# A narrow cross-attention: the mask moved into spare contraction rows, one score a step, the row maximum split without VectorE, twelve of sixteen low halves on GpSimd

**Profiler page.** How to read it: one execution, slowest core, us unless ns; L and a number is a source line. 1 busy time by engine, 2 the same in 40 slices (tenths; PEclk the granted TensorE clock), 3 DMA queues, 4 the chain that set the end, 5 groups by cost and what they waited for, 6 DMA issues and landing times. The chain is left out here.

```text
span 1650.4 us, 22727 instructions
## 1 busy us (share of the span) xinstructions
PE 1561.6 (95%) x7405; PEld 1157.6 (70%) x7405; DVE 1009.6 (61%) x2097; ACT 888.5 (54%) x1625; POOL 377.8 (23%) x320
## 2 busy tenths in 40 slices
PE   7999999999999988998889999897999999999997
PEld 5878777778784443487466666785777877778774
DVE  3036776766775872275378884672357677676773
ACT  4235666555664440265138886462466667666661
POOL 0001111111112340054126664451011011110131
PEclk9999999999999999999999999998999999999999
DMA  9431222111165008162282210555321122211130
GB/s 317 127 115 58 84 76 80 59 47 67 51 255 196 25 20 304 66 202 95 90 162 32 34 23 15 201 172 210 109 85 52 56 83 76 67 48 56 51 126 14
DMA packets 82008, 165.39 MB, mean 100 GB/s; under 512 B 6752, under 2 KB 48864, under 8 KB 72464
## 3 DMA queue, kind: packets, MB, share of 16 engines
q1 hardware_dynamic: 81936, 164.50, 30.9%
HBM read 141.93 MB, written 17.04 MB: 96 GB/s over the span
## 5 line engine op out<-in xcount | busy, mean ns | idle before, releaser
L2609 POOL TENSOR_TENSOR L2x_p_lo<-L2x_e_t,L2x_p_hi 128x512 fp32r<-128x512 f32 x80 | 105.2, 1326 | 63.1 <-ACT L2x_p_hi L2795 62.3
L1386 DVE TENSOR_TENSOR L3x_k_lo<-bank,L3x_k_hi 128x512 fp32r<-128x512 f32 x128 | 86.0, 687 | 52.4 <-ACT L3x_k_hi L1278 52.0
L734 DVE TENSOR_TENSOR L0x_k_lo<-bank,L0x_k_hi 128x512 fp32r<-128x512 f32 x128 | 85.2, 686 | 53.6 <-ACT L0x_k_hi L636 53.6
L963 POOL TENSOR_TENSOR L3x_v_lo<-L3x_v_raw,L3x_v_hi 128x512 fp32r<-128x512 f32 x32 | 40.5, 1299 | 301.5 <-ACT L3x_v_hi L1269 301.5
L359 POOL TENSOR_TENSOR L0x_v_lo<-L0x_v_raw,L0x_v_hi 128x512 fp32r<-128x512 f32 x32 | 40.6, 1306 | 297.0 <-ACT L0x_v_hi L627 297.0
L636 ACT ACTIVATE L0x_k_hi<-bank 128x512 fp32r<-128x512 f32 x128 | 73.9, 598 | 51.2 <-PE bank L509 50.6
L2838 DVE CUSTOM_DVE_ANT_0 L2x_junk<-bank,L2x_mask 128x512 f32<-128x512 f32 x128 | 85.2, 688 | 19.7 <-PE bank L2695 10.0
L1278 ACT ACTIVATE L3x_k_hi<-bank 128x512 fp32r<-128x512 f32 x128 | 74.1, 605 | 41.7 <-PE bank L1128 41.4
L723 DVE CUSTOM_DVE_ANT_0 L0x_s<-bank,L0x_mask 128x512 f32<-128x512 f32 x128 | 80.8, 687 | 3.9 <-PE bank L432 2.0
L1375 DVE CUSTOM_DVE_ANT_0 L3x_s<-bank,L3x_mask 128x512 f32<-128x512 f32 x128 | 80.8, 687 | 3.9 <-PE bank L1026 1.7
L630 ACT ACTIVATE L0x_s<-L0x_s,L0x_neg_max 128x2048 f32<-128x2048 f32 x32 | 64.3, 2008 | 30.1 <-DVE L0x_neg_max L727 30.1
(11 more groups left out here) (650 smaller groups left out, 4443.6 us busy)
## 6 DMA issues: line engine op xcount, KB each, us to landing
L0x_w_q<-in_L0x_kq SPq DMA_DIRECT2D x8, 1024.0 KB, 5.5
L0x_values<-L0x_v_raw SPq DMA_DIRECT2D x32, 256.0 KB, 2.2
L0x_w_o<-in_L0x_o SPq DMA_DIRECT2D x8, 1024.0 KB, 4.8
L0x_v_raw<-L0x_values SPq DMA_DIRECT2D x8, 1024.0 KB, 4.8
L1a_w_o<-in_L1a_o SPq DMA_DIRECT2D x8, 1024.0 KB, 6.7
L2a_w_o<-in_L2a_o SPq DMA_DIRECT2D x8, 1024.0 KB, 7.5
L3x_w_q<-in_L3x_kq SPq DMA_DIRECT2D x8, 1024.0 KB, 5.4
L3x_w_o<-in_L3x_o SPq DMA_DIRECT2D x8, 1024.0 KB, 4.7
```

The costliest lines, as they stand in the source:

```text
L734: dve.tensor_tensor(p_lo[:, kt % 4, :], ring_bank(kt)[:], bits(p_hi[:, kt % 4, :]), ALU.subtract).then_inc(p_ready, 1)
L1386: dve.tensor_tensor(p_lo[:, kt % 4, :], ring_bank(kt)[:], bits(p_hi[:, kt % 4, :]), ALU.subtract).then_inc(p_ready, 1)
L2609: pool.tensor_tensor(p_lo[:, t % 8, :], e_of(t), bits(p_hi[:, t % 8, :]), ALU.subtract).then_inc(low_pool, 1)
```

**Old kernel.**

| | before |
|---|---|
| median of 3 runs | 1648.43 us (1646.08 to 1650.54) |
| the profiled execution, its own time | 1652.2 us |
| its span, from first to last instruction | 1650.4 us |
| busy in the span: PE / PEld / DVE / ACT / POOL | 95% / 70% / 61% / 54% / 23% |
| granted TensorE clock, mean | 0.992 |
| stage L2x in it | 805.9 to 1029.3 us |

**Reference program.**

```python
query = (x @ w_q.T).reshape(..., 8, 4, 128, 16);  key = value-side: (ctx @ w_k.T), (ctx @ w_v.T), 8 heads of 16
scores = einsum('bghnd,bgsd->bghns', query, key) / 16 ** 0.5
scores = where(mask, scores, finfo.min)            # the mask drops the last context rows
attention = softmax(scores);  out = einsum('bghns,bgsd->bghnd', attention, value)
return out.reshape(128, 512) @ w_out.T
```

**Change tried.**

1. **Mask in spare rows.** Rows 64 to 127 of the stacked keys now hold the mask of 64 query rows, and the same rows of `q_st` an identity. A group's 512 query columns are reordered so that the first 256 are query rows 0 to 63 of all four heads and the last 256 rows 64 to 127; the first half is multiplied with a second stack of keys (`k_first`, which carries mask rows 0 to 63), the second half with `k_st` (mask rows 64 to 127). The turned score is two matmuls of 256 columns in place of two of 512.
2. **Maximum split without DVE's diagonal and ACT's rounding.** DVE reduces twice (rounded and not), POOL subtracts the two on 128 x 4, PE stacks queries and maxima with two matmuls (`stack_queries`), DVE multiplies with a 0/1 pattern into `q_st` (`keep_queries`). Each group's `part_max` has its own buffer.
3. **One score a step.** From step 11 of group 0 on, each step holds one score, of a chunk that is 21 steps on (`scores_at`, `LEAD = 5`). Group 1's scores keep the old pattern.
4. **Who splits.** POOL makes twelve low halves a group, DVE four (tiles 2, 6, 10, 15); for tiles 2 and 6 DVE also does ACT's rounding.
5. **Stage start and loads.** POOL blanks two more key stacks, ACT and DVE copy the mask into the stacks, DVE makes the mask before the layer norm. `k_first` is loaded for each group where `q_st` was. In `latent_attention` (stages L1a and L2a) the first two 1 MB loads of `w_o` are issued at the stage's own start, ahead of `following(sp)`, and no longer by the stage before.

```diff
-    POOL_TILES = (0, 1, 2, 4, 5, 6, 8, 9, 10, 14)
+    DVE_TILES = (2, 6, 10, 15)
+    DVE_ROUNDS = (2, 6)
+    LEAD = 5
...
-        chunks_at = lambda j: [n for n in range(16) if n * 11 // 16 == j]
+
+        def scores_at(t):
+            second = [(1, n) for n in range(16) if n * 11 // 16 == t]
+            u = t + LEAD + 16
+            return second + ([divmod(u, 16)] if 32 <= u < NG * 16 else [])
...
+                def keep_max_low(g):
+                    rows = max_rows[g % 2]
+                    pool.wait_ge(max_ready, g * 2 + 2)
+                    pool.tensor_tensor(rows[:, 48 + HG:48 + 2 * HG], neg_max[:], bits(rows[:, 48:48 + HG]),
+                                       ALU.subtract).then_inc(max_low, 1)
...
                 for t in range(NG * KT):
+                    if t % KT == 10 and t // KT + 1 < NG:
+                        keep_max_low(t // KT + 1)
                     if by_pool(t):
...
-                def spread_max(g):
-                    pe.wait_ge(diag_ready, g + 1)
-                    pe.matmul(core.bank[4][:], core.ones[:], diag[:].rearrange("p h q -> p (h q)"),
-                              start=True, stop=True).then_inc(m_ready, 1)
+                def stack_queries(g):
+                    pe.wait_ge(max_low, g + 1)
+                    if g >= 2:
+                        pe.wait_ge(o_kept, g - 1)
+                    pe.matmul(out_bank(g)[:], ident_r[:], q_sc[g % 2][:], start=True, stop=False)
+                    pe.matmul(out_bank(g)[:], max_rows[g % 2][:], idents[:], start=False, stop=True).then_inc(m_ready, 1)
...
-                    keys = slice(j * P, (j + 1) * P)
-                    pe.matmul(st_bank(t)[:], k_st[g % 3][:, keys], q_st[g % 2][:], start=True, stop=False)
-                    pe.matmul(st_bank(t)[:], mask_sb[:, keys], idents[:], start=False, stop=True).then_inc(st_ready, 1)
+                    for a, k in enumerate((k_first[g % 2], k_st[g % 3])):
+                        half = slice(a * 256, (a + 1) * 256)
+                        mm = pe.matmul(st_bank(t)[:, half], k[:, j * P:(j + 1) * P], q_st[g % 2][:, half],
+                                       start=True, stop=True)
+                    mm.then_inc(st_ready, 1)
...
-                        for n in chunks_at(j):
-                            score(g + 1, n)
-                        if j == 13:
-                            spread_max(g + 1)
+                    for of, n in scores_at(t):
+                        score(of, n)
+                    if g + 1 < NG and j == 13:
+                        stack_queries(g + 1)
...
+                def keep_queries(g):
+                    dve.wait_ge(m_ready, g + 1)
+                    dve.tensor_tensor(by_half(q_st[g % 2][0:64, :]), by_head(out_bank(g)[0:64, :]), by_head(heads_sb[:]),
+                                      ALU.mult).then_inc(m_kept, 1)
...
-                        dve.wait_ge(hi_ready, t + 1)
+                        if by_act(t):
+                            dve.wait_ge(hi_ready, rounded(t))
+                        else:
+                            dve.wait_ge(exp_done, t + 1)
+                            if t >= 8:
+                                dve.wait_ge(pv_done, t - 7)
+                            dve.tensor_copy(p_hi[:, t % 8, :], e_of(t)).then_inc(round_dve, 1)
+                            dve.wait_ge(round_dve, t + 1 - rounded(t))
...
+                    if t == 2:
+                        dve.wait_ge(stacks_blank, 2)
+                        copy_mask(2)
                     if g + 1 < NG and j == 15:
                         keep_v(g + 1)
...
-                sp.dma_start(w_o[b][:], a["o"][b]).then_inc(o_in[b], 16)
...
+                for b in range(2):
+                    sp.dma_start(w_o[b][:], a["o"][b]).then_inc(o_in[b], 16)
                 following(sp)
```

More of the change, by code:

```diff
@@ L189, in vector @@
                           ALU.mult).then_inc(self.xn_ready, 1)
+        if meanwhile is not None:
+            meanwhile()
         dve.wait_ge(self.turned, 1)
@@ L2522, in narrow_cross_attention @@
         idents = st.sb("idents", [P, HG * P], F32R)
+        ident_r = st.sb("ident_r", [P, P], F32R)
+        max_rows = [st.sb(f"max_rows{b}", [P, P], F32R) for b in range(2)]
         k_hi = st.sb("k_hi", [P, SK], F32R)
@@ L2529, in narrow_cross_attention @@
         k_st = [st.sb(f"k_st{b}", [P, SK], F32R) for b in range(2)]
+        k_first = [st.sb(f"k_first{b}", [P, SK], F32R) for b in range(2)]
         q_st = [st.sb(f"q_st{b}", [P, HG * P], F32R) for b in range(2)]
@@ L2532, in narrow_cross_attention @@
         junk = st.sb("junk", [P, 2, 512])
-        part_max = st.sb("part_max", [P, HG, NC])
+        part_max = [st.sb(f"part_max{b}", [P, HG, NC]) for b in range(2)]
         neg_max = st.sb("neg_max", [P, HG])
-        diag = st.sb("diag", [P, HG, P])
         o_st = [st.sb(f"o_st{b}", [VW, HG * P]) for b in range(2)]
@@ L2557, in narrow_cross_attention @@
         k_in = [st.sem(f"k_in{b}") for b in range(3)]
+        k_first_in = [st.sem(f"k_first_in{b}") for b in range(2)]
+        keys_blank = st.sem("keys_blank")
+        mask_moved = st.sem("mask_moved")
+        mask_copied = st.sem("mask_copied")
         q_sc_in = [st.sem(f"q_sc_in{b}") for b in range(2)]
-        q_st_in = [st.sem(f"q_st_in{b}") for b in range(2)]
         v_kept = st.sem("v_kept")
@@ L2596, in _ @@
                 for b in range(2):
-                    pool.memset(bits(k_st[b][:]), 1.0 / 32)
-                    pool.memset(bits(q_st[b][:]), 0.0)
+                    pool.memset(bits(k_st[b][:]), 1.0).then_inc(keys_blank, 1)
+                for b in range(2):
+                    pool.memset(bits(k_first[b][:]), 1.0).then_inc(keys_blank, 1)
+                for b in range(2):
+                    pool.memset(bits(max_rows[b][:, 0:48]), 0.0)
+                    pool.memset(bits(max_rows[b][:, 48 + 2 * HG:P]), 0.0)
+                pool.tensor_tensor(ident_r[:], core.ident[:], core.ones[:], ALU.mult)
+                for b in range(2):
                     pool.memset(bits(v_st[b][:]), 1.0)
@@ L2689, in score @@
                     h, c = n // NC, n % NC
+                    if n == 0 and g < 3:
+                        pe.wait_ge(mask_copied, 4 + g // 2)
                     if n == 0:
@@ L2763, in _ @@
                 norm.scalar(act)
+                act.wait_ge(mask_ready, 1)
+                act.wait_ge(keys_blank, 4)
+                for b in range(2):
+                    act.activation(k_first[b][64:128, :], bits(mask_sb[0:64, :]), ACT.Copy).then_inc(mask_moved, 1)
                 for n in range(NC):
@@ L2773, in _ @@
                 act.wait_ge(stacks_blank, 1)
-                def keep_max(g):
-                    act.wait_ge(m_ready, g + 1)
-                    act.activation(q_st[g % 2][64:128, :], core.bank[4][64:128, :], ACT.Copy).then_inc(m_hi_kept, 1)
                 def keep_output(g):
@@ L2782, in keep_output @@
                         act.wait_ge(o_in[g % 2], 48 * (g // 2))
[L2783 removed]
+                    act.activation(by_head(o_st[g % 2][:]), by_half(out_bank(g)[0:VW, :]), ACT.Copy).then_inc(o_kept, 1)
                 def exponential(t):
@@ L2791, in round_p @@
                 def round_p(t):
+                    if not by_act(t):
+                        return
                     act.wait_ge(exp_done, t + 1)
@@ L2928, in latent_attention @@
         w_kb = [st.sb(f"w_kb{b}", [P, HG, P]) for b in range(2)]
-        w_o = [st.sb(f"w_o{b}", [P, HG, D]) for b in range(2)]
         w_a_in = st.sem("w_a_in")
@@ L2943, in issue @@
                 sp.dma_start(w_kb[b][:], a["kb"][b]).then_inc(w_in[b], 16)
-                sp.dma_start(w_o[b][:], a["o"][b]).then_inc(o_in[b], 16)
         following = yield issue
+        w_o = [st.sb(f"w_o{b}", [P, HG, D]) for b in range(2)]
         norm = LayerNorm(core, st, core.bank[0])
@@ L3562, in layouts @@
     a["ident_4"] = np.tile(a["ident"], (1, HG))
+    a["head_rows"] = np.concatenate([np.ones((48, HG * P), np.float32),
+                                     np.tile(np.repeat(np.eye(HG, dtype=np.float32), P, axis=1), (4, 1))])
     return a
```

118 lines of the change are left out of this document (64 added, 54 removed).

**After the run.** New time over old: 0.9956, so close to no change.

| | before | after |
|---|---|---|
| median, seven runs of each on one chip | 1648.43 us (1645.83 to 1653.02) | 1641.53 us (1636.97 to 1647.14) |
| span of the profiled execution | 1650.4 us | 1639.7 us |
| stage L2x, like for like | 223.7 us | 217.0 us |

The ratio is 0.9956, with a 95% interval of 0.9938 to 0.9973. The change is faster, by 6.9 us where 12.3 were forecast.

A forecast was written before the change was run, and what follows sets the result against it. PE, ACT, POOL and DVE each have 15 to 16 us a group, so waits between them decide. Groups 1 to 5 -10.0, group 0 +2.3, group 6 -2.8, group 7 -0.5, start -1.3: -12.3, giving 1636 us, range 1622 to 1643.

The forecast's parts named there:

- the walk: Step-by-step order of a group priced with measured delays: 19.2 us a group, 1636 us in total; chance 0.52.
- the rival with both casts held: At each group's end both value casts wait behind a whole POOL instruction: groups of 20.5 us, total 1645; chance 0.18.
- the start of the loop: From last maximum to first turned score in L2x: 2.5 us instead of 3.76, a saving of 1.3.
- tiles 2 and 6: DVE's extra copy from the bank delays its low half: PE stalls 1.2 us, twice a group, 2.4 in all.
- tile 15: DVE's low half of this tile, after the maximum, comes late: PE stalls 0.45 us a group.
- the stacking's wait: Stacking matmuls wait for POOL's small subtraction, which stands behind the low half of tile 9: 0.15 us a group.
- signs of being right: Passes 0.92 us apart, 1.2 us stalls at turned scores 6 and 10, no score waits for maxima after step 16, longer casts.
- one such delay of 0.96: At a group's end one DVE cast of values waits 0.96 us for a POOL instruction; some 0.5 reaches PE.
- Group 0: First 16 steps: eleven at DVE's pace with copies, 17.0 us, then five, 5.6: 22.6 for 20.35, +2.3.
- its 16.3 a group: Rival: all waits fit and POOL sets the pace, groups of 16.3 us, total 1618; chance 0.20.
- The half matmul at a whole pass's price: Rival: 256 columns cost PE a whole pass, a step 1.15 us, a group 20.5, total near 1645; chance 0.05.
- the stretched low halves: Rival: DVE stretches POOL's twelve low halves; at 1.85 us each a group is 22.4, total 1660; chance 0.05.

The follow-up runs named there:

- e6: Kernel before, with only the `w_o` loads of L1a and L2a moved to the stage's own start: 1651.26 us, ratio 1.0004.
- e4: Changed kernel with the two casts of values on ACT at step 8 of the group before, instead of DVE: 1638.29 us, ratio 0.9936.
- e3: Changed kernel with the two casts of values written as a maximum over one element, still on DVE: 1637.63 us, ratio 0.9932.
- e10: e8 with the third stack's mask copied in step 9 of group 0, not step 2: 1619.02 us, ratio 0.9829.
- e8: e7 with POOL's small subtraction one tile earlier, ahead of the low half of tile 9: 1623.51 us, ratio 0.9847.
- e9: Changed kernel with the third stack's mask copied in step 9 of group 0, not step 2: 1641.66 us, ratio 0.9955.
- e5: Changed kernel with the next group's scores bunched in steps 0 to 10 as before, the rest kept: 1648.83 us, ratio 1.0002.
- e1: Changed kernel with the rounding of tiles 2 and 6 back on ACT: 1635.47 us, ratio 0.9921.
- e7: Changed kernel with e2 and e4 together, maxima last on DVE and value casts on ACT: 1625.21 us, ratio 0.9853.
- e2: Changed kernel with DVE's queries and low half ahead of the step's maximum: 1634.61 us, ratio 0.9908.

**Why the prediction was right, and where its size was off.**

**The direction and the shape** were right, and the measured 1641.5 us lies 1.5 us inside the upper end of the range, between the walk's 1636 and the 1645 of the rival with both casts held. Groups 1 to 5 take 19.88 us each for 21.2 (19.2 forecast), the start of the loop is 1.55 us shorter for 1.3, group 7 and what follows it 0.35 for 0.5, the other new work and the loads cost nothing (e6 for the loads). The start's chain reads as priced: from the last maximum to the first turned score 2.36 us (3.76 in the earlier trace rows, 2.5 forecast).

```profile
842.49 0.08 DVE L2893 DVE_READ_ACCUMULATOR2_ANT L2x_part_max<- 128x1 f32 x1
842.61 0.17 DVE L2898 TENSOR_REDUCE L2x_max_rows<-L2x_part_max 128x4 fp32r<-128x16 f32 x1
...
842.93 0.20 POOL L2633 TENSOR_TENSOR L2x_max_rows<-L2x_neg_max,L2x_max_rows 128x4 fp32r<-128x4 f32 x1 [24.89 <-DVE L2x_neg_max L2902]
...
844.85 0.36 PE L2754 MATMUL bank<-L2x_q_st,L2x_k_first 128*128 128x256 f32 x1 [0.87 <-DVE L2x_q_st L2906]
```

**The walk of a group** held at each stall but one. Steps of 0.93 us for 0.92; tiles 2 and 6, forecast 1.2 each, cost 1.15; the queries 0.52 for 0.55; tile 15 alone 0.44 for 0.45 (e4, which has no casts there); the stacking's wait next to nothing for 0.15. Of the signs of being right, one failed in part: scores do wait for maxima behind step 16, once a group (3.3 us of PE in six groups), behind the held casts. Two terms were too small.

- *"I charge one such delay of 0.96, of which some 0.5 reaches PE"*: both casts are held, each time. Together they take 1.93 us where two free ones and one delay are 1.53, and 0.81 us of it reaches PE (19.88 against the 19.07 of e3 and e4). The argument that DVE meets the end of a POOL instruction as well as its start failed: the first cast waits for the end of one (929.35), and by then the next has begun (929.32), so the second cast waits through the whole of it (to 930.67).
- The restart of PE behind a wait, which the walk has at nothing: the first turned score of a step that begins so takes up to 0.1 us more, some five times a group, 0.5 us. The earlier trace rows had shown it, in a turned score of 0.50 us beside one of 0.40, and I didn't price it. That the restart itself costs it is only read from the timelines; no run takes it apart.

With both, 19.2 - 0.5 + 0.8 + 0.5 - 0.15 = 19.85. Over five groups this is 3.3 us of the 5.6 by which the table's -6.7 misses -12.3. Group 6 is 0.95 above the 18.4 forecast; its first eleven steps, with the same stalls, take 14.1 us for 13.4, the last five 5.2 for 5.0.

**Group 0** is another 1.4 us: 24.03 for 22.6. The last five steps took 5.7 for 5.6, the first eleven 18.3 for 17.0. The mask copy in them was priced right (1.27 for 1.2); what the sum put at nothing is PE's clock, which is at half for 6.8 us there. Without that stretch the group is 1.9 us shorter (e10 against e8). In the change's own order no run takes the stretch away without moving the copy and meeting another (e9), so there the share of the 1.4 us is argued, not shown.

**The rivals.** Both casts held each time was right as a mechanism, and its price, a group of 20.5, too high: it let all 1.3 us more reach PE, where 0.8 us of the casts' delay does in all. POOL is no bound: 92 us of work in 118.8, and no kernel reached its 16.3 a group; e10 comes nearest with 16.93. The half matmul at a whole pass's price and the stretched low halves (mean 1.29 us) did not occur.

**What the gain consists of.** e5 says that without the spreading of the scores there is none. What the spreading gives alone, without the narrower matmuls, no run shows; the time that they free on PE is spent waiting in the change as made (99.9 us busy of 118.8). e1 says that the rounding by DVE costs 1.0 us a group and gives 1.0 once, in the last.

**What to carry to other kernels.**

When four engines are loaded alike, price the order on each before the work: here two moves, the maxima behind the low half and the casts to another engine (e7), brought 16 us on top of the 7 of the whole change, more than the two add up to alone: a group is 2.65 us shorter with both, 1.41 and 0.81 with one (e2, e4). Ask of each small copy between SBUF and SBUF what POOL does at that moment. And give one-time work of a loop's start a place in which PE has something to do and nothing needs its result soon: step 9 was too near to its first reader in step 11 (e9).

**What the runs showed of the hardware that I had not expected.**

- A cast of 128x256 takes 0.29 us on DVE when POOL is idle at its start, and 1.39 when POOL has just begun an instruction. At the stage's start a layer-norm instruction of 128x512 on DVE takes 4.74 us, for 0.55 before, beside POOL's blanks, which only write: it starts in the first of them and ends 0.3 us behind the third. PE is busy with the key projection until 815.6 and does not wait for it. POOL and DVE, by start:

```profile
803.60 3.56 POOL L2617 MEMSET L2x_k_st<- 128x2048 f32 x2 [30.20 <-issue]
804.43 4.74 DVE L188 TENSOR_SCALAR L2x_ln_xn<-x,L2x_ln_mean_var,L2x_ln_small 128x512 f32<-128x512 f32 x1 [0.60 <-ACT L2x_ln_small L200]
807.09 3.83 POOL L2619 MEMSET L2x_k_first<- 128x2048 f32 x2
```

- A pause of 1.51 us, in a stretch in which PE had been busy 3.55 of 5.97 us, goes with 6.8 us at half the clock in all eight kernels with the mask copy in step 2. With the copy in step 9 the clock stayed at 1.00 there (e9, e10), though e10 still has a pause of 1.21 us; PE had then been busy 4.42 and 4.30 of 5.97 us. The runs don't part the pause's length from the work ahead of it.
